# A two-stream pseudo-inverse on one core: where the row product, the side work and the dot of the last row are done

### What is the reference?

```python
def moore_penrose_iter_pinv(x, iters=6):
    abs_x = jnp.abs(x)
    col = abs_x.sum(axis=-1)
    row = abs_x.sum(axis=-2)
    z = jnp.swapaxes(x, -1, -2) / (jnp.max(col) * jnp.max(row) + 1e-15)
    I = jnp.eye(x.shape[-1], dtype=x.dtype)
    for _ in range(iters):
        xz = x @ z
        z = 0.25 * z @ (13.0 * I - xz @ (15.0 * I - xz @ (7.0 * I - xz)))
    return z
...
prod = expA @ (pinv @ (expC @ v_aug))
ctx = prod[..., :-1] / jnp.maximum(prod[..., -1:], 1e-08)
ctx = ctx.transpose(0, 2, 1, 3).reshape(B, N, C)
return ctx @ proj_w + proj_b
```

### What was edited?

- The turn of the other pair's last column into a row is issued after all 24 products of `square` and no longer after half of them.
- Side work on TensorE is issued behind the second pair's half-step and no longer behind the first pair's; VectorE's part of it is issued ahead of the second pair's `border`.
- From the fifth step on (the third iteration) the dot of the last row is a Square with a sum on ScalarE, which spreads two head blocks and no longer three. VectorE spreads four. Their constants are added on GpSimd.
- The last product of a set signals, and no longer each one.
- The first-layer weights of the experts: the larger part is loaded behind the second-layer weights during the front, the rest in 16 pieces, two with each of the first eight steps of the last group.

```diff
+        def left_blocks(n):
+
+            return HM if n < 4 else 2
+
+        def sides_a(g, n, k):
+
+            per = [2 + left_blocks(m) for m in range(STEPS)]
+            return 2 * (g * sum(per) + sum(per[0:n])) + (k + 1) * per[n]
+
+        def turned(g, it):
+
+            return 44 * g + 6 * min(it, 2) + 8 * max(it - 2, 0)
...
             sp.dma_start(w2a[:, :, :], w2).then_inc(w2_in, 16)
+            sp.dma_start(w1h, w1[:, 0:DH_, :].rearrange("e p n -> p e n")).then_inc(w1_in, 16)
...
+            def rest_of_w1(e):
+
+                for k in range(2):
+                    sp.wait_ge(x_ok[k], STEPS * (GROUPS - 1) + 1 + e)
+                for u in range(2):
+                    sp.dma_start(w1l[DL_ * u:DL_ * (u + 1), e, :],
+                                 w1[e, DH_:D, HID // 2 * u:HID // 2 * (u + 1)]).then_inc(w1_in, 16)
+
+            for t in range(PAIRS - 4):
                 token_rows(t)
-                if t == PAIRS - 5:
-                    for k in range(2):
-                        sp.wait_ge(x_ok[k], STEPS * (GROUPS - 1) + 1)
-                    sp.dma_start(w1h, w1[:, 0:DH_, :].rearrange("e p n -> p e n")).then_inc(w1_in, 16)
-                    for u in range(2):
-                        sp.dma_start(w1l[DL_ * u:DL_ * (u + 1)],
-                                     w1[:, DH_:D, HID // 2 * u:HID // 2 * (u + 1)].rearrange("e p n -> p e n"),
-                                     ).then_inc(w1_in, 16)
-                    sp.dma_start(b1_rows[:, :], b1.rearrange("e (m p) -> (e m) p", p=128)).then_inc(w1_in, 16)
+            for e in range(3):
+                rest_of_w1(e)
+            sp.dma_start(b1_rows[:, :], b1.rearrange("e (m p) -> (e m) p", p=128)).then_inc(w1_in, 16)
+            token_rows(PAIRS - 4)
+            for e in range(3, E):
+                rest_of_w1(e)
+            for t in range(PAIRS - 3, PAIRS - 1):
+                token_rows(t)
...
-                pool.wait_ge(dot_ok, nth(g, n, k))
+                it = n // 2
+                if n % 2 == 0 and it >= 2:
+                    pool.wait_ge(d_ok[k], d_count(g, n))
+                    pool.tensor_scalar(kept[k][:, :], edge_y[k][:, NPATCH:N], KEEP, KEEP * SHIFT[it], ALU.mult,
+                                       ALU.add).then_inc(turn_ok, 1)
+                if it < 2:
+                    pool.wait_ge(dot_ok, 2 * (4 * g + n) + k + 1)
+                else:
+                    pool.wait_ge(dot_a_ok, 2 * (8 * g + n - 4) + k + 1)
                 dst, done, before_ = ((edge_s[k][:, NPATCH:N], d_ok[k], d_count(g, n)) if n % 2 == 0 else
-                                      (dot_turn[k][:, :], turn_ok, 3 * (2 * (ITERS * g + n // 2) + k)))
+                                      (dot_turn[k][:, :], turn_ok, turned(g, it) + (2 if it >= 2 else 0) + 3 * k))
                 for c, (to, of) in enumerate(((slice(0, 128), slice(0, 128)), (slice(64, 96), slice(32, 64)),
                                               (slice(32, 64), slice(64, 96)))):
-                    pool.tensor_copy(dst[to], dot[k][of, :]).then_inc(done, 1)
+                    if n % 2 == 0 and it >= 2:
+                        pool.tensor_scalar(dst[to], dot[k][of, :], GAMMA, None, ALU.add).then_inc(done, 1)
+                    else:
+                        pool.tensor_copy(dst[to], dot[k][of, :]).then_inc(done, 1)
                     pool.wait_ge(done, before_ + c + 1)
                 if n % 2:
                     last = n == STEPS - 1
                     if last and g:
                         pool.wait_ge(wv_done, 2 * (2 * g + k - 1))
-                    pool.tensor_scalar(edge_f[k][:, NPATCH:N] if last else edge_y[k][:, NPATCH:N], edge_y[k][:, NPATCH:N], KEEP,
-                                       dot_turn[k][:, 0:1], ALU.mult, ALU.add).then_inc(d_ok[k], 1)
+                    corner_to = (edge_f if last else edge_y)[k][:, NPATCH:N]
+                    if it < 2:
+                        pool.tensor_scalar(corner_to, edge_y[k][:, NPATCH:N], KEEP, dot_turn[k][:, 0:1], ALU.mult,
+                                           ALU.add).then_inc(d_ok[k], 1)
+                    else:
+                        pool.tensor_tensor(corner_to, kept[k][:, :], dot_turn[k][:, :], ALU.add).then_inc(d_ok[k], 1)
...
                 edge = (edge_s if n % 2 else edge_y)[k]
-                act.wait_ge(edge_done, 2 * (r + 1))
+                act.wait_ge(edge_done, r + 1)
                 act.copy(edge[:, 0:NPATCH], edges[k]).then_inc(edge_ok, 1)
                 act.wait_ge(edge_ok, r + 1)
                 for t in range(2):
                     act.activation(outer_l[k][:, t, :], edge[:, 0:NPATCH], ACT.Copy,
                                    scale=tile_of[:, t:t + 1]).then_inc(sides_a_ok, 1)
                 act.wait_ge(d_ok[k], d_count(g, n))
-                for h in range(HM):
+                for h in range(left_blocks(n)):
                     act.activation(outer_r[k][:, h, :], edge[:, :], ACT.Copy,
                                    scale=head_of[:, h:h + 1]).then_inc(sides_a_ok, 1)
+                if n >= 4:
+                    act.activation(squares[:, :], edge[:, :], ACT.Square, accum_out=dot[k][:, :]).then_inc(dot_a_ok, 1)
...
                 dve.wait_ge(edge_ok, edge_number(g, n, k) + 1)
                 dve.wait_ge(d_ok[k], d_count(g, n))
-                dve.tensor_tensor(outer_r[k][:, HM:HH, :], edge[:, :].unsqueeze(1).broadcast_to([128, HH - HM, N]),
-                                  head_of[:, HM:HH].unsqueeze(2).broadcast_to([128, HH - HM, N]),
+                skip = left_blocks(n)
+                dve.tensor_tensor(outer_r[k][:, skip:HH, :], edge[:, :].unsqueeze(1).broadcast_to([128, HH - skip, N]),
+                                  head_of[:, skip:HH].unsqueeze(2).broadcast_to([128, HH - skip, N]),
                                   ALU.mult).then_inc(sides_v_ok, 1)
-                first = (0.0 if it < 2 else GAMMA) if n % 2 == 0 else KEEP * SHIFT[it]
-                total = dot_part[k] if it < 2 else dot[k]
-                dve.tensor_tensor_reduce(out=dot_out[k][:, :], in0=edge[:, :], in1=edge[:, :], scale=1.0, scalar=first,
-                                         op0=ALU.mult, op1=ALU.add, accum_out=total[:, :]).then_inc(
-                                             dot_step if it < 2 else dot_ok, 1)
                 if it < 2:
+                    dve.tensor_tensor_reduce(out=dot_out[k][:, :], in0=edge[:, :], in1=edge[:, :], scale=1.0,
+                                             scalar=KEEP * SHIFT[it] if n % 2 else 0.0, op0=ALU.mult, op1=ALU.add,
+                                             accum_out=dot_part[k][:, :]).then_inc(dot_step, 1)
                     dve.wait_ge(dot_step, 2 * (4 * g + n) + k + 1)
                     dve.scalar_tensor_tensor(dot[k][:, :], edge[:, NPATCH:N], DROP_S if n % 2 else DROP_T,
                                              dot_part[k][:, :], ALU.mult, ALU.add).then_inc(dot_ok, 1)
                 dve.tensor_tensor(logit[0:rows, t, :], RB[k][0:rows, 256:256 + E], bgb[0:rows, :],
                                   ALU.add).then_inc(logit_ok, 1)
 
...
+            def beside(g, n):
+
+
+                if n in (1, 7):
+                    context(2 * g - 2 + n // 7)
+                if n in (3, 9):
+                    t = 2 * g - 2 + n // 9
+                    residual(t, 0, 128)
+                    residual_written(t)
+                    statistics(t, 0, 128)
+                    statistics_written(t)
+                    variance(t, 0, 128)
+                if n in (4, 10):
+                    layer_norm(2 * g - 2 + n // 10, 0, 128)
+                if n == 6:
+                    logits(2 * g - 2, 0, 128)
+                if n == 0 and g > 1:
+                    logits(2 * g - 3, 0, 128)
+
             dve.wait_ge(hb_ok, 2)
             dve.wait_ge(masks_ok, 5)
             dve.wait_ge(eye_ok, 12)
             for g in range(GROUPS):
                 for n in range(STEPS):
                     for k in range(2):
+                        if n == STEPS - 1 and g < GROUPS - 1:
+                            begin(g + 1, k)
+                        step(g, n, k)
+                        if g and k == 1:
+                            beside(g, n)
                         if n < STEPS - 1:
-                            step(g, n, k)
                             border(g, n + 1, k)
-                        else:
-                            if g < GROUPS - 1:
-                                begin(g + 1, k)
-                            step(g, n, k)
-                            if g < GROUPS - 1:
-                                border(g + 1, 0, k)
-                    if g and n in (1, 7):
-                        context(2 * g - 2 + n // 7)
-                    if g and n in (3, 9):
-                        t = 2 * g - 2 + n // 9
-                        residual(t, 0, 128)
-                        residual_written(t)
-                        statistics(t, 0, 128)
```

(62 more changed lines are left out.)

### Where does the old version spend its time?

The page is one execution under the profiler, slowest core; times in us unless marked ns, Lnnn a source line. Parts: engine busy times, 40 slices in busy tenths (PEclk is TensorE's granted clock), DMA queues, the critical chain, the costliest instruction groups (busy, mean ns, idle before and its releaser), DMA issues.

```text
span 548.0 us, 21335 instructions
## 1 busy us (share of the span) xinstructions
PE 479.5 (87%) x8649; PEld 379.5 (69%) x8649; DVE 337.3 (62%) x1012; ACT 270.8 (49%) x983; POOL 255.8 (47%) x538
## 2 busy tenths in 40 slices
PE   7989999997997799888988786888878999999991
PEld 7877777766665566655666564565656899999991
DVE  4347777776789867787687853778467233333320
ACT  1135555552767656665565652666120355555550
POOL 5222322252478736674566623567006146565532
PEclk9979999999999999999999997999657799999997
DMA  8271000000100000000000084000011033323321
GB/s 263 77 302 51 2 0 1 1 1 0 63 4 4 5 4 4 19 4 18 4 18 4 14 277 79 7 15 4 17 31 26 11 45 45 46 43 45 46 30 22
DMA packets 12604, 22.62 MB, mean 41 GB/s; under 512 B 2176, under 2 KB 9504, under 8 KB 12384
## 3 DMA queue, kind: packets, MB, share of 16 engines
q1 hardware_dynamic: 7472, 16.38, 9.4%
q0 software_dynamic: 4608, 4.72, 6.2%
q10 hardware_dynamic: 432, 0.21, 0.2%
HBM read 17.25 MB, written 4.06 MB: 39 GB/s over the span
## 4 chain that ended last, share of the span: by engine, by line
PE 66%; DVE 17%; DMA 6%; issue 6%; ACT 2%; SPq 0%; POOLq 0%; DVEq 0%; ACTq 0%
PE sx L1506 8%; PE sx L1488 8%; PE sx L1400 5%; PE sx L1671 5%; DMA out<-area,idx_add 5%; PE sx L1496 4%; PE sx L1384 4%; DVE spare L1017 3%; PE duo L1686 3%; PE bank L1466 3%; PE sx L1675 3%; PE bank L1686 3%; PE duo L1319 3%; PE sx L1391 2%; DVE area L993 2%
## 5 line engine op out<-in xcount | busy, mean ns | idle before, releaser
L1488 PEld LDWEIGHTS sx<-area 64*64 64x64 f32 x4608 | 103.9, 134 | 27.6 <-issue 9.7
L1488 PE MATMUL sx<-area 64*64 64x65 f32 x4608 | 114.7, 223 | 5.0 <-issue 4.9
L1506 PE MATMUL sx<-spare,outer_l 64*64 64x390 f32 x768 | 86.2, 492 | 0.0
L602 POOL DMA_INDIRECT out<-area,idx_add x24 | 39.9, 1663 | 54.4 <-DMA out<-area,idx_add 37.7
L538 POOL COPY edge_s<-dot 128x1 f32<-128x1 f32 x144 | 26.7, 186 | 56.4 <-DVE dot L1022 25.5
L552 POOL TENSOR_TENSOR area<-area,eye_stay 128x390 f32<-128x390 f32 x48 | 45.9, 967 | 2.0
L1466 PE MATMUL bank<-ident,col 64*64 64x64 f32 x384 | 30.8, 235 | 18.2 <-DVE col L989 14.2
L1007 DVE SCALAR_TENSOR_TENSOR area<-area,sx 128x780 f32<-128x780 f32 x48 | 45.9, 957 | 0.3
L538 POOL COPY dot_turn<-dot 128x1 f32<-128x1 f32 x144 | 26.8, 186 | 36.0 <-DVE dot L1027 23.4
L786 ACT ACTIVATE area<-sx,area 128x128 f32<-128x128 f32 x144 | 39.8, 375 | 2.4 <-PE sx L1675 1.8
L1671 PE MATMUL sx<-area 128*128 128x128 f32 x288 | 38.9, 288 | 1.6 <-issue 0.8
(11 more groups left out here) (306 smaller groups left out, 1089.3 us busy)
## 6 DMA issues: line engine op xcount, KB each, us to landing
w2a<-w SPq DMA_DIRECT2D x1, 4608.0 KB, 14.0
area<-xp SPq DMA_DIRECT2D x8, 384.0 KB, 8.7
big<-w SPq DMA_DIRECT2D x1, 3072.0 KB, 13.0
big<-w SPq DMA_DIRECT2D x2, 768.0 KB, 16.6
front<-b SPq DMA_DIRECT2D x1, 768.0 KB, 4.6
x_rows<-front SPq DMA_DIRECT2D x16, 48.0 KB, 2.0
out<-hid SPq DMA_DIRECT2D x16, 48.0 KB, 2.0
tokw<-tok_w SPq DMA_DIRECT2D x1, 576.0 KB, 5.6
```

The lines of the kernel that those rows point to most:

```text
L602: pool.indirect_dma_start(out=out, out_offset=bass.IndirectOffsetOnAxis(ap=idx_add[:, j:j + 1], axis=0), in_=yout[j % 2], in_offset=None, ...
L1488: pe.matmul(P[k][halves[t], u, h, :], src[halves[u], t, h, 0:NPATCH], src[halves[u], t, h, :], start=(h == 0), stop=False)
L1506: pe.matmul(P[k][halves[t], u].rearrange("p h n -> p (h n)"), outer_l[k][halves[u], t, :], outer_r[k][halves[u]].rearrange("p h n -> p (h ...
```

### How fast was the old version?

| | before |
|---|---|
| median of 3 runs | 546.45 us (542.42 to 550.17) |
| profiled execution: time, span | 549.8 us, 548.0 us |
| busy PE / DVE / ACT / POOL | 479.5 / 337.3 / 270.8 / 255.8 us |
| mean granted TensorE clock | 0.947 |
| inverse stage in the span | from about 137 us to about 386 us |
| first group, 29 us of its later steps (157 to 186 us): busy PE / DVE / ACT / POOL | 23.70 / 27.18 / 21.36 / 23.50 us |
| DMA share, 312 to 330 us | 0.77 |

### What was expected?

TensorE was taken to bound the inverse stage where side work is threaded in, sharing it with VectorE elsewhere. Gains of 4.9, 6 and 1.6 us sum to 12.5, giving 534 us, between 524 and 544 with 8 chances in 10.

### What happened to the run time?

New time over old: 0.9627, so faster.

| | before | changed |
|---|---|---|
| median | 547.92 us (542.42 to 550.17, 4 runs) | 524.64 us (521.70 to 529.11, 4 runs) |
| ratio, 95% interval | | 0.9627 (0.9569 to 0.9685) |
| span of the profiled execution | 548.0 us | 521.8 us |

A forecast was written before the change was run, and what follows sets the result against it.

The forecast's parts named there:

- all three terms of the sum: Inverse stage: 4.9 us for the gap, 6 for the side waits, 1.6 for turn and VectorE's relief; 12.5 us.
- the way to 525 us: Whole kernel: near 525 us, not 534, if VectorE's relief counts as well as the side waits closing.
- The gap behind the weights' transfer: TensorE's gap right behind the experts' first-layer weights; with the transfer early or in pieces, all 4.9 us gained.
- The side waits, 6 us of 9.5: TensorE's waits for context (5.5) and normalised rows (4.0); a further half-step of time behind the second pair gains 6 us.
- The waits for the last column should vanish with the later turn: Inverse stage: TensorE's 12.9 us of waits for the last column should vanish, but the time need not.
- GpSimd then decides: Each iteration: GpSimd's 6.82 busy us, with additions, two more instructions and waits between dependent ones, come close to 8.25.
- 1.6 us for the turn and VectorE's relief together: Whole stage: later turn, and VectorE losing the dot (0.21 us, 0.94 beside a GpSimd addition) but gaining a block; 1.6 us.
- The way to a slower kernel: Dot reaches GpSimd later from ScalarE; longer chain costs 1 us in each of 16 late iterations, less 4.9: 557 us.

### Why was the prediction right, and too small?

The prediction said 534 us (524 to 544) and faster by over 2% with 0.55. Measured were 524.64 us, faster by 3.7%: the direction and the likeliest class were right, the time lies at the edge of the range, and the gain (23.3 us by the medians, about 20 by the ratio) is well above the 12.5 counted. By the stage all three terms of the sum were too small. The prediction did name the way to 525 us, that VectorE's relief counts as well; it took it for less likely, and that is what came.

**Main cause.** The side work (context, layer norm, router) now runs behind the second pair's half-step, with the dot of the last row off VectorE, so that TensorE no longer waits for the side work (9.5 us before), and the waits for the last column did not grow in their place but fell from 17.1 to 12.8 us over the inverse stage. In the changed kernel, putting the side work back behind the first pair costs 9 us (533.69 us), and putting the dot back on VectorE costs 6 us (530.63 us). The two belong together: the side order alone, in the kernel before, brought nothing in the timed runs (545.65 us against 543.69 beside it) and 4.2 us in the stage of its trace, where it is worth 9.7 us in the changed kernel. With the order alone the pair of half-steps at the layer norm grew from 4.24 to 5.39 us in the third group; in the changed kernel it takes 4.12 us, and 5.37 with the dot put back on VectorE. The second cause is that the late transfer of the experts' weights is gone: with it put back the kernel took 529.46 us, 4.8 more, and the stage 7.3 us more.

**The gap behind the weights' transfer, counted at 4.9 us.** The cause was right and the size too small. The gap also does not fall behind the transfer, as the prediction had it, but in its last part (DMA share 0.83 during the gap). The group with the gap was 7.3 us longer at that step than the group before it (14.22 us against 6.97 in the kernel before), and putting the transfer back lengthens it by 7.4 us (the timed median rose by 4.8 us only). The sum took the gap alone and left out what follows: TensorE resumes at a granted clock of 0.50, which over 4.2 us loses 2.1 us (an estimate from these two numbers).

**The side waits, 6 us of 9.5.** Moving the work closed them both, and the 6 us were too few: with the order undone in the changed kernel the stage took 9.7 us more. But their price is not a number of their own: made alone in the kernel before, the same order gave 4.2 us of the stage in its trace and nothing in the timed runs. Closing those waits there let others open: TensorE's waits for the last column rose from 12.2 to 17.2 us (9.3 and 2.9 before; 9.3, 4.0 and 3.9 with the order alone; from 187 us on).

**The waits for the last column should vanish with the later turn, but the time need not, as "GpSimd then decides".** The waits did not vanish: 12.8 of 17.1 us over the stage are left, with up to 2.1 us at the end of a group. That GpSimd decides holds where there is no side work. GpSimd has nearly nine tenths of the chain there, an iteration takes 8.40 us after 8.25, and the first group gained 0.6 us of the stage's 24.5. It fits that the later turn is worth little: with it undone the kernel took 525.27 us, within the noise of 524.64 (3.8 us more in the stage of one trace, 1.3 of them at a lowered clock). In the groups with side work it does not hold, as they leave GpSimd slack: 58.4 us of the third group have 40.1 us of GpSimd, where an iteration of 8.40 us without side work has 7.17.

**1.6 us for the turn and VectorE's relief together.** This is the step that failed. GpSimd's limit, read in the group without side work, was applied to all four. VectorE's relief (the dot to ScalarE, with one head block in return) is worth 6 us by itself, all in the groups with side work, 2.2 to 2.4 us in each. The term priced the dot by its length; what it costs is when it runs. Beside GpSimd's additions it takes 0.94 us and not 0.21, in front of the next eviction that TensorE waits for. The prediction gave the 0.94 us and did not follow it to the instruction behind it: at the layer norm's step of the third group the half-step took 2.87 us with the dot and its block stretched, and 1.62 us without.

**The way to a slower kernel**, a longer GpSimd chain in every late iteration at 1 us each (557 us; the sum gives 557.5), came true at 0.15 us an iteration, read in the first group; the groups with side work all got shorter.

The parts undone one at a time add up to 27.1 us of the stage (7.3, 9.7, 6.3, 3.8, 0.0), more than its 24.5, so they overlap by 2.6 us. In this order they are the late transfer, the side work behind the first pair, the dot on VectorE, the turn midway and the many signals.

### What carries over to other kernels?

When side work is moved to where TensorE need not wait for it, ask what stands behind it on the engine that does it: here the next border and its dot, which ran late and into GpSimd's additions, so that the order paid only with the dot elsewhere. A limit found in one stretch (GpSimd without side work) says nothing of the stretches in which other engines wait; size each group by its own rows. A wait that is taken away where another engine is nearly full, as the turn's was, moves and does not vanish.

### What did the runs show of the hardware?

- VectorE instructions that read both operands in SBUF stretched beside two GpSimd additions of 128x390 (1.97 us): from 0.35 to 1.05 us the 128x195 block, from 0.21 to 0.94 us the 128x65 dot, which ended within 0.1 us of the second addition. An eviction of 128x780 that reads PSUM took 0.96 us at 272.51 us with GpSimd doing no such addition, and 0.95 us at 276.64 us with one from 277.14 us on. The Trainium skill, "SBUF — State Buffer", section "SBUF: two separate sides", states that the port pair which VectorE with two SBUF inputs shares with a GpSimd instruction that reads SBUF is an exclusive lock and not a bandwidth split; the trace agrees, with the 1.05 and 0.94 us beside 1.97 us of additions.
- In the last part of a transfer of 4.5 MB (DMA share 0.81 to 1.03) TensorE stood still for 4.5 to 5.0 us without a wait that the profile names, in all three kernels that have it (4.93, 4.54 and 4.98 us), and no longer when 3 MB of it come in the front and the rest in 96 KB pieces (no unexplained wait over 0.7 us from 110 to 370 us). Earlier in the same transfer, at a share of 1.03, TensorE worked 4.98 of 5.0 us. What held it is open; that the loading of instructions was held up would fit, but no run shows it.
- After 4.93 us without work TensorE was granted 0.50 of its clock, the 1.2 GHz level, for the next 4.2 us. Between groups 2 and 3 of the changed kernel, after a wait of 1.77 us for a last column, the granted clock was 0.62 from 244.8 to 248.0 us, and this passage took 6.8 us where the other two took 5.6 and 5.8.
- Short waits hide in TensorE's busy time: two half-steps shrank from 4.76 to 4.26 us while the products looked busy throughout; only the weight loads showed waits of 0.17 us, one in each half-step, 0.34 of the 0.50 us. One signal in place of four changed nothing (523.42 us against 524.64).
